# Layer 0's mixture of experts on sorted token tiles instead of on all tokens, with the attention, the values and layer 1 laid out by tokens

**Profiler page.** How to read it: one execution, slowest core, us unless ns; L and a number is a source line. 1 busy time by engine, 2 the same in 40 slices (tenths; PEclk the granted TensorE clock), 3 DMA queues, 4 the chain that set the end, 5 groups by cost and what they waited for, 6 DMA issues and landing times.

```text
span 5429.5 us, 60462 instructions; the slowest of 8 cores (5396.1 to 5429.5 us)
## 1 busy us (share of the span) xinstructions
PE 4625.8 (85%) x19536; PEld 1975.3 (36%) x19928; DVE 1925.2 (35%) x3167; ACT 1055.1 (19%) x1734; POOL 636.6 (12%) x1058
## 2 busy tenths in 40 slices
PE   3799999999999999999999997577777657878786
PEld 0244444444444444444444443222222223333332
DVE  3432332323323234233242112642434136443623
ACT  1110110101101011011010110145455622122120
POOL 2101001011020110201102011022221100000000
PEclk8799999999999999999999998787887778889898
DMA  2321426245272452633625435033331263435353
GB/s 63 51 39 61 76 38 95 40 55 78 36 99 41 51 82 36 83 55 48 88 40 64 69 43 68 4 51 51 54 51 34 54 196 109 129 104 152 91 140 103
DMA packets 175290, 382.70 MB, mean 70 GB/s; under 512 B 20105, under 2 KB 32522, under 8 KB 172050
## 3 DMA queue, kind: packets, MB, share of 16 engines
q0 software_dynamic: 96736, 243.84, 29.0%
q1 hardware_dynamic: 78258, 134.99, 8.7%
HBM read 429.61 MB, written 121.63 MB: 102 GB/s over the span
## 4 chain that ended last, share of the span: by engine, by line
PE 75%; DVE 6%; DMA 6%; issue 5%; ACT 4%; another core or an unknown queue 2%; SPq 1%; POOL 1%; ACTq 0%; DVEq 0%; POOLq 0%
PE pb L535 18%; PE pb L517 18%; PE pb L523 17%; PE pb L1178 7%; PE pb L1229 4%; DMA wu_sb<-wu 3%; ACT expT L864 3%; PE pb L825 2%; PE pb L773 2%; PE pb L847 1%; PE pb L699 1%; DMA pool<-wl 1%; DVE Ss L1291 1%; PE pb L965 1%
## 5 line engine op out<-in xcount | busy, mean ns | idle before, releaser
L517 PE MATMUL pb<-xn,wg_sb 128*128 128x512 bf16 x4512 | 1094.1, 383 | 49.3 <-DMA wu_sb<-wu 43.9
L523 PE MATMUL pb<-xn,wu_sb 128*128 128x512 bf16 x4518 | 1084.4, 380 | 4.7
L535 PE MATMUL pb<-hprime,wd_sb 128*128 128x512 bf16 x4516 | 991.0, 379 | 4.8
L545 ACT ACTIVATE sg<-pb 128x512 f32<-128x512 f32 x576 | 344.0, 597 | 2653.2 <-PE pb L517 2653.2
L566 DVE TENSOR_TENSOR sg<-sg,pb 128x512 f32<-128x512 f32 x512 | 351.8, 687 | 1062.9 <-PE pb L523 1062.9
L517 PEld LDWEIGHTS pb<-xn,wg_sb 128*128 128x128 bf16 x4608 | 452.6, 98 | 608.2 <-issue 75.0
L523 PEld LDWEIGHTS pb<-xn,wu_sb 128*128 128x128 bf16 x4608 | 452.6, 98 | 549.6 <-issue 10.6
L535 PEld LDWEIGHTS pb<-hprime,wd_sb 128*128 128x128 bf16 x4608 | 450.9, 98 | 543.7
L578 DVE COPY eo<-pb 128x512 f32<-128x512 f32 x288 | 199.1, 691 | 788.8 <-PE pb L535 788.8
L864 ACT ACTIVATE expT<-pb,neg 128x512 bf16<-128x512 f32 (+3 forms) x640 | 377.5, 621 | 320.9 <-PE pb L825 208.2
L568 DVE TENSOR_TENSOR hprime<-sg,cbc 128x512 bf16<-128x512 f32 x512 | 354.4, 692 | 54.8 <-DVE sg L566 1.8
(11 more groups left out here) (199 smaller groups left out, 2660.4 us busy)
## 6 DMA issues: line engine op xcount, KB each, us to landing
pool<-wl SPq DMA_DIRECT2D x384, 256.0 KB, 2.7
comb<-eo POOLq DMA_DIRECT2D x288, 256.0 KB, 4.1
wg_sb<-wg POOLq DMA_DIRECT2D x144, 256.0 KB, 4.6
wu_sb<-wu POOLq DMA_DIRECT2D x144, 256.0 KB, 5.4
wd_sb<-wd POOLq DMA_DIRECT2D x9, 4096.0 KB, 36.4
wl<-w POOLq DMA_DIRECT2D x64, 256.0 KB, 4.2
x<-x SPq DMA_DIRECT2D x4, 2048.0 KB, 33.9
xtile<-x SPq DMA_DIRECT2D x4, 2048.0 KB, 18.6
```

What stands on the lines that cost most here:

```text
L517: last = te.matmul(t.pb[q % 2][:], t.wg_sb[mc % 2][:, kc, :], t.xn[:, kc, qs(q)], start=(kc == 0), stop=(kc == 7))
L523: last = te.matmul(t.pb[2 + q % 2][:], t.wu_sb[mc % 2][:, kc, :], t.xn[:, kc, qs(q)], start=(kc == 0), stop=(kc == 7))
L535: last = te.matmul(t.pb[4 + j % 2][:], t.wd_sb[:, mc, hc, :], t.hprime[:, mc, qs(q)], start=(mc == 0), stop=(mc == 15))
L545: a.activation(t.sg[i % 2][:], t.pb[i % 2][:], AF.Silu).then_inc(s["s_sg"], 1)
```

**Starting point.**

- time, median of 3 runs: 5433.23 us (5416.96 to 6133.22)
- profiled execution, its span on the slowest core: 5429.5 us
- spans of the 8 cores: 5396.1 to 5429.5 us
- TensorE busy: 4625.8 us, 85%
- VectorE, ScalarE, GpSimd busy: 35%, 19%, 12%
- read from and written to HBM: 429.61 MB, 121.63 MB

**Computes.**

```python
xn = layernorm(x)                                   # x: 8 x 2048 x 1024
# layer 0: 16 heads, latent kv (rank 256) and q (rank 512), rope on 32 dims
kv_c = rmsnorm(xn @ W_kv) * g_kv;  q_c = xn @ W_q
k = [kv_c @ W_kdec, rope(xn @ W_krope)];  q = [q_c @ W_qdec, rope(q_c @ W_qrope)]
s = (causal_softmax(q k^T / sqrt(96)) @ (kv_c @ W_vdec)) @ W_o
# layer 0: 8 experts, each token uses its best 2, and one shared expert
_, idx = top_k(xn @ gate_w.T + beta, 2);  c = sigmoid(logits) at idx, else 0
eo = (silu(xn @ gate[e]) * (xn @ up[e])) @ down[e]  # 1024 -> 2048 -> 1024, e = 0..7
g = silu(sum_e c[:, e] * eo[e] + shared_expert(xn))
x = x + s * g
# layer 1
xn = layernorm(x);  xt = layernorm(xn) * ln_w + ln_b;  p = xt shifted by one token
K, V = (mixes of xt and p) @ Wk.T, @ Wv.T;  R = sigmoid(mix @ Wr.T)
S = scan over tokens: S = S * sigmoid(decay) + K
s = xn + (R * ((S * exp(first) + K) * V)) @ Wo.T
g = silu(relu(xn @ W1 + b1) @ W2 + b2)              # 1024 -> 4096 -> 1024
x = x + s * g
```

**Change tried.** The program is written anew.

- Layer norm works on rows of tokens, and a transpose on TensorE makes the copy by features. Keys, queries and values go to DRAM and come back by heads.
- The shared expert runs on all tokens. The router then ranks each token's two choices, sorts the 4096 (token, choice) pairs by expert into 39 tiles of 128 slots (each expert's share is rounded up to whole tiles) and writes the token numbers of the slots to DRAM.
- The expert stage goes through the 39 tiles twice, once for each half of the hidden width: 78 visits. The tiles form three streams of 13 that take turns, and each stream keeps its own half expert (gate, up and down, 6 MB in bf16) in SBUF. Weights are fetched by indirect DMA; where the expert is that of the stream's tile before, the indices lie out of bounds, so that nothing is fetched. A visit gathers 128 rows of normed x, transposes them, runs 32 matmuls of 512 columns for gate and up and 16 for down, with the tokens as the stationary operand. The second pass adds to what the first one stored.
- Up, down and the weights of layer 1 are turned into bf16 in DRAM beforehand, by 90 DMAs that run beside the other stages. Gate is turned by the load.
- The attention computes the output by tokens: the exponentials are the stationary operand and 65 columns of values are moving, four matmuls for each block of 512 queries.
- The update of x and layer 1's second matmuls are by tokens too; three quarters of the update run inside layer 1.

The core of the diff; the sections left out are the same kind of rewriting for the other engines.

```diff
-def pe_moe(te, t, s):
-    for e in range(9):
-        if e < 8:
-            for q in range(NQG):
-                te.wait_ge(s["v_ln"], V_LN * (q + 1))
-                if e * NQG + q > 0:
-                    te.wait_ge(s["v_cbc"], e * NQG + q)
-                te.matmul(t.pb[6][:], t.sel[:, e, :], t.c_sb[:, qs(q)],
-                          start=True, stop=True).then_inc(s["p_cbc"], 1)
-        for mc in range(16):
-            n = e * 16 + mc
-            te.wait_ge(s[f"wg{mc % 2}"], 16 * (n // 2 + 1))
-            te.wait_ge(s[f"wu{mc % 2}"], 16 * (n // 2 + 1))
-            for q in range(NQG):
-                i = n * NQG + q
-                te.wait_ge(s["g_ln"], G_LN * (q + 1))
-                if i >= 2:
-                    te.wait_ge(s["s_sg"], i - 1)
-                for kc in range(8):
-                    last = te.matmul(t.pb[q % 2][:], t.wg_sb[mc % 2][:, kc, :],
-                                     t.xn[:, kc, qs(q)], start=(kc == 0), stop=(kc == 7))
-                last.then_inc(s["p_gu"], 1)
-                if i >= 2:
-                    te.wait_ge(s["v_h"], i - 1)
-                for kc in range(8):
-                    last = te.matmul(t.pb[2 + q % 2][:], t.wu_sb[mc % 2][:, kc, :],
-                                     t.xn[:, kc, qs(q)], start=(kc == 0), stop=(kc == 7))
-                last.then_inc(s["p_gu"], 1)
-        te.wait_ge(s["wd"], 16 * (e + 1))
-        for hc in range(8):
-            for q in range(NQG):
-                j = e * 32 + hc * NQG + q
-                if hc == 0:
-                    te.wait_ge(s["v_h"], e * 64 + 60 + q + 1)
-                if j >= 2:
-                    te.wait_ge(s["v_ev"], j - 1)
-                for mc in range(16):
-                    last = te.matmul(t.pb[4 + j % 2][:], t.wd_sb[:, mc, hc, :],
-                                     t.hprime[:, mc, qs(q)], start=(mc == 0), stop=(mc == 15))
-                last.then_inc(s["p_dn"], 1)
...
-def pool_moe(g, t, s, aps, dram):
-    for e in range(9):
-        for mc in range(16):
-            n = e * 16 + mc
-            if n >= 2:
-                g.wait_ge(s["p_gu"], 8 * (n - 1))
-            g.dma_start(out=t.wg_sb[mc % 2][:], in_=aps["wg"][e, mc]).then_inc(s[f"wg{mc % 2}"], 16)
-            g.dma_start(out=t.wu_sb[mc % 2][:], in_=aps["wu"][e, mc]).then_inc(s[f"wu{mc % 2}"], 16)
-            if mc == 1:
-                if e == 0:
-                    g.wait_ge(s["v_ln"], V_LN * NQG)
-                else:
-                    g.wait_ge(s["p_dn"], 32 * e)
-                g.dma_start(out=t.wd_sb[:], in_=aps["wd"][e]).then_inc(s["wd"], 16)
-        for k in range(32):
-            j = e * 32 + k
-            g.wait_ge(s["v_ev"], j + 1)
-            g.dma_start(out=dram["comb"][:, k // NQG, qs(k % NQG)], in_=t.eo[j % 2][:],
-                        accum_op=(ALU.bypass if e == 0 else ALU.add)).then_inc(s[f"acc{j % 2}"], 16)
...
+def pool_cv(g, s, aps, dram, k):
+
+    if k >= 2:
+        g.wait_ge(s[f"cv{k % 2}"], 16 * (k // 2))
+    if k < 64:
+        hf, b = k // 32, k % 32
+        e, which, half = b // 4, (b // 2) % 2, b % 2
+        r = ((e * 2 + hf) * 2 + half) * 128
+        r2 = (e * 2 + half) * 128
+        src, dst = (aps["eut"], dram[f"ut{hf}"]) if which == 0 else (aps["edt"], dram[f"dt{hf}"])
+        src, dst = src[r:r + 128, :], dst[r2:r2 + 128, :]
...
+def pe_att(te, t, s):
+    te.wait_ge(s["vl"], 64)
+    te.wait_ge(s["s_yd"], 32)
+
+    def score(u):
+        h, g, kt = UNITS[u]
+        if g == 0 and kt == 0:
+            te.wait_ge(s[f"kq{h % 2}_ux"], 96 * (h // 2 + 1))
+        if u >= 2:
+            te.wait_ge(s["s_ex"], u - 1)
+        q0 = max(512 * g, 128 * kt)
+        n = 512 * (g + 1) - q0
+        te.matmul(t.pb[4 + u % 2][:, 0:n], t.kh[h % 2][:, tk(kt)], t.qh[h % 2][:, q0:q0 + n],
+                  start=True, stop=True).then_inc(s["p_sc"], 1)
+
+    def av(u):
+        h, g, kt = UNITS[u]
+        G = 4 * h + g
+        if DIAG[u]:
+            te.wait_ge(s["v_mk"], NDIAG[u])
+        te.wait_ge(s["s_ex"], u + 1)
+        if kt == 0 and G >= 2:
+            te.wait_ge(s["v_ao"], G - 1)
+        j0 = max(0, kt - 4 * g)
+        for j in range(j0, 4):
+            last = te.matmul(t.pb[6 + G % 2][:, 65 * j:65 * j + 65],
+                             t.eT[u % 4][:, tk(j - j0)], t.V[:, kt, 65 * h:65 * h + 65],
+                             start=(kt == 0 and j == 0), stop=(kt == 4 * g + j),
+                             skip_group_check=True)
+        last.then_inc(s["p_av"], 1)
+
+    for u in range(640):
+        score(u)
+        if u >= 2:
+            av(u - 2)
...
+def visit(v):
+    hf, r, st = v // NJ, (v % NJ) // 3, v % 3
+    return hf, st, 13 * st + r
+
+
+def pool_w(g, t, s, aps, dram, w, piece):
+    hf, st, j = visit(w)
+    ix = bass.IndirectOffsetOnAxis
+    if piece < 2:
+        if w >= 3:
+            g.wait_ge(s["p_u"], 64 + 2 * (w - 3) + piece + 1)
+        for kh in range(2):
+            c = 2 * piece + kh
+            g.indirect_dma_start(out=t.wg[st][:, c, :, :].rearrange("p a b -> p (a b)"), out_offset=None,
+                                 in_=aps["egt"], in_offset=ix(ap=t.idxg[:, j:j + 1], axis=0),
+                                 element_offset=(hf * 4 + c) * 128 * 2048,
+                                 bounds_check=t.r8191, oob_is_err=False
+                                 ).then_inc(s[f"ew{piece}_{st}"], 16)
+        g.indirect_dma_start(out=t.wu[st][:, piece, :, :].rearrange("p a b -> p (a b)"), out_offset=None,
+                             in_=dram[f"ut{hf}"], in_offset=ix(ap=t.idxu[:, j:j + 1], axis=0),
+                             element_offset=piece * 128 * 4096,
+                             bounds_check=t.r2047, oob_is_err=False
+                             ).then_inc(s[f"ew{piece}_{st}"], 16)
+    else:
+        if w >= 3:
+            g.wait_ge(s["p_ed"], w - 2)
+        for half in range(2):
+            g.indirect_dma_start(out=t.wdn[st][:, half, :, :].rearrange("p a b -> p (a b)"), out_offset=None,
+                                 in_=dram[f"dt{hf}"], in_offset=ix(ap=t.idxu[:, j:j + 1], axis=0),
+                                 element_offset=half * 128 * 4096,
+                                 bounds_check=t.r2047, oob_is_err=False
...
+def pool_exp(g, t, s, aps, dram, k):
+    wait_cv(g, s, 64)
+    g.wait_ge(s["tos"], 32)
+    g.wait_ge(s["xst0_w"], 128)
+    g.wait_ge(s["xst1_w"], 128)
+    g.wait_ge(s["p_av"], 640)
+    g.wait_ge(s["v_ao"], 64)
+    for w in range(3):
+        pool_x(g, t, s, dram, w)
+    for w in range(3, NV + 1):
+        if w < NV:
+            pool_w(g, t, s, aps, dram, w, 0)
+            pool_x(g, t, s, dram, w)
+            pool_w(g, t, s, aps, dram, w, 1)
+        if w > 3:
+            pool_w(g, t, s, aps, dram, w - 1, 2)
+        if w % 3 == 0 and k < NCV:
+            pool_cv(g, s, aps, dram, k)
+            k += 1
+    while k < NCV:
+        pool_cv(g, s, aps, dram, k)
+        k += 1
...
+def pe_exp(te, t, s):
+    te.wait_ge(s["v_ao"], 64)
+    te.wait_ge(s["v_route"], R_P)
+
+    def xt(v):
+        te.wait_ge(s[f"wgu{v % 3}_xg"], XGBASE[v % 3] + 16 * (v // 3 + 1))
+        if v > 0:
+            te.wait_ge(s["s_ext"], v)
+        for k in range(8):
+            last = te.transpose(bb(t.pb[4])[:, tk(k)], t.xg[v % 3][:, tk(k)], t.idb[:])
+        last.then_inc(s["p_ext"], 1)
+
+    def gu(v, sub):
+        st = v % 3
+        k = 3 * v + sub
+        b = 2 * (k % 2)
+        te.wait_ge(s[f"ew{sub}_{st}"], 48 * (v // 3 + 1))
+        if sub == 0:
+            te.wait_ge(s["s_ext"], v + 1)
+            if v > 0:
+                te.wait_ge(s["v_t"], 64 + 2 * v)
+        elif v >= 2:
+            y_done(te, s, v - 2)
+        for kc in range(8):
+            last = te.matmul(t.pb[b][:], t.xT[v % 2][:, kc, :],
+                             t.wg[st][:, 2 * sub + kc // 4, kc % 4, :],
+                             start=(kc == 0), stop=(kc == 7))
+        last.then_inc(s["p_g"], 1)
+        if sub == 0 and v > 0:
+            te.wait_ge(s["v_h"], 64 + 2 * v)
+        for kc in range(8):
+            last = te.matmul(t.pb[b + 1][:], t.xT[v % 2][:, kc, :], t.wu[st][:, sub, kc, :],
+                             start=(kc == 0), stop=(kc == 7))
+        last.then_inc(s["p_u"], 1)
+
+    def down(v):
+        st = v % 3
+        k = 3 * (v + 1) + 2
+        b = 2 * (k % 2)
+        te.wait_ge(s[f"ew2_{st}"], 32 * (v // 3 + 1))
+        te.wait_ge(s["s_eht"], v + 1)
+        if v + 1 < NV:
+            te.wait_ge(s["v_h"], 64 + 2 * (v + 1) + 1)
+        else:
+            te.wait_ge(s["v_h"], 64 + 2 * v + 2)
+        for half in range(2):
+            for ic in range(8):
+                last = te.matmul(t.pb[b + half][:], t.hT[v % 2][:, ic, :],
+                                 t.wdn[st][:, ic // 4, ic % 4, cs(half)],
+                                 start=(ic == 0), stop=(ic == 7))
+        last.then_inc(s["p_ed"], 1)
+
+    def ht(v):
+        te.wait_ge(s["v_h"], 64 + 2 * v + 2)
```

(170 more changed lines are left out.)

2484 lines of the change are left out of this document (1380 added, 1104 removed).

**Forecast.** TensorE was taken to bound the kernel where the change acts, routed matmuls falling from 12288 to 3744. Stage terms of 200, 376, 520, 960, 350 and 950 us summed to 3356; predicted 3350 us, range 3020 to 3750.

**After the run.** New time over old: 0.690, so faster.

The kernel after took 3729.96 and 3757.88 us in its undisturbed runs (3808.49 at most in four), against 5416.96 to 5433.23 us before: a ratio of 0.690, 95% interval 0.684 to 0.697. In some executions of either kernel the cores of one die ran at a lower clock and the time was longer; they are left out of every ratio here. The prediction was 3350 us, with a range of 3020 to 3750 us.

The account below looks back on a forecast made before the run.

Parts of the forecast that it names:

- the attention, forecast at 520 us: Attention stage: exponentials keep ScalarE busy 377.5 us, projections leave the stage, TensorE stays near ScalarE's pace; 520 us, possibly 430 or 650.
- Shared expert and router: Stage after the latents: 1536 matmuls at 0.232 us are 356 us, with the router 376 us.
- Latents: Layer norm and latents: about 640 matmuls and a chain over VectorE and ScalarE, 200 us.
- Routed experts: The 78 visits: 3744 matmuls at 0.232 us are 869 us, with 1248 transposes for about 90: 960 us.
- stalls for weights: Routed experts: some 20 half-expert fetches of some 55 us queue as three streams change together; 350 us added, possibly 100 or 650.
- Update and layer 1: Last stage: took 910 us before; part of the update now lies in it, waits between chunks shrink: 950 us.
- The strongest way to be slower: Expert visits: indirect loads cost full price even out of bounds, 4290 us instead of 1310, about 6340 in all; slower: chance 0.02.

**Why the prediction was right on the cause and wrong on the time.**

**What made the kernel faster.** The main cause is the number of expert matmuls. The change runs each token through its two chosen experts in tiles of 128 tokens, 3744 matmuls of 512 columns instead of 12288. The kernel before with six of its nine experts left out took 3343 us instead of 5431, 348 us for each expert, and at that price the dropped matmuls are worth 1936 us; the measured gain is about 1680 us. The stages without experts moved by only 103 us in sum (2218 to 2115). The prediction had this right, with 0.232 us for each matmul.

**Step that failed: the attention, forecast at 520 us, took 825.** The sum priced the attention by TensorE and ScalarE alone and left out the 32 DMAs beside it that turn half of the up and down weights into bf16 in DRAM. Two of them are always outstanding, and in the middle of the pause they kept the core's 16 DMA engines busy for 98.2% of the time. The loads of keys and queries share those engines, and the issue of one of them was stuck for 342.93 us, until the last conversions ended; TensorE stood for 323.0 us. Without that pause the attention took 502 us, near the 520 of the term, but in part by luck: the term took TensorE's granted clock as 0.78, as in that stage before, and it was 0.50. TensorE was then busy for 418 us and ScalarE for 383 us, so that TensorE and not ScalarE had the more work. With the same conversions held back until the attention had got further, the pause was 29.8 us, the attention 537 to 558 us, and the whole kernel 3439 to 3456 us instead of 3730 to 3758. With the slot table and the attention output moved in large packets, holding the conversions back was the only difference between 3687 to 3730 us and 3464 to 3471 us. That shows the cause. The weights of the first three visits, which are loaded just ahead of the conversions, have a smaller part in it: where the held-back conversions left a pause, of 30 to 39 us on cores 4 to 7, these loads ran beside it. Two narrower reasons fell: with the 4992 four-byte packets of the slot table made into 128 the time did not move (3728 to 3751 us), and with the attention output stored in large packets too it was still 3687 to 3730 us.

The Trainium skill, "DMA: Bandwidth & Descriptors", section "Queues, rings and completion order", states that each DMA engine takes turns between the queues that have work, and stays with one for a whole packet. The trace agrees in part. From 950 to 1230 us, within the pause, the queue of the conversions moved 1401 packets and the other one, with the 4-byte packets of the slot table, 2941: two for one and not one for one. With the table and the attention output in large packets it was about one for one, 1435 to 1572 packets from 930 to 1230 us on one core. The packets of the conversions' queue then took 3.1 us of an engine each (93.5% of 16 engines' 300 us). By turns of that length a head's loads, 192 packets of 4 KB or 12 for each engine, would take some 38 us; this is an estimate. The last of them took 115.6 us from issue to landing, with loads and a store of the same queue ahead of them. Whether turns explain all of that is open.

**Shared expert and router: forecast 376 us, took 436.** The 1536 matmuls took 335 us, less than forecast. The term lacked the same contention: four loads of values stand in the queue ahead of the stores of the down results, their issue took 94.58 us, and TensorE waited 100.6 us. With nearly all conversions left out their issue took 2.90 us, this pause was gone, and the kernel took 3351 and 3395 us.

**Latents: forecast 200 us, took 342.** The term was a guess without a row behind it: 640 matmuls at 0.232 us are 148 us, which left 52 us for all the rest. TensorE alone was busy for 194 us, at a granted clock of 0.83. Conversions explain some 36 us (without nearly all of them the stage ended at 302 to 311 us instead of 333 to 354); the rest are the stage's own waits, among them 59.6 us for normalized tiles of VectorE, and no run took them apart.

**Routed experts: forecast 960 us and 350 us of stalls for weights, took 1177.** The stalls were oversized. A half expert was priced at 55 us from one load of 4 MB in 36.4 us, and the fetches of the three streams were expected to queue. On core 5 TensorE waited 2.7 us for all that precedes its expert matmuls, and 127.2 us for gathered rows, which travel in the same queue as the weights. Its work took 1046 us, not 960, at a granted clock of 0.81 where the experts had 0.98 before: waits of 131 us instead of 350 and 86 us more of work make the -133. That is the split of a core whose clock was low. On core 3, at 0.93, the work took 950 us, as forecast, and the waits 255 us: 122.1 for gathered rows, 64.2 for hidden values of VectorE, the rest mostly in short gaps for which the profile shows no cause. Either way no core waited for a weight, so the reason given for the 350 us was wrong, and the waits that came had others. Gathering the rows ahead of the same visit's first weight piece changed nothing (3719 to 3744 us), so what exactly delays the rows is open.

**Update and layer 1: forecast 950 us, took 948.** The reasons given hold too: TensorE's work rose from 704 to 829 us with a part of the update in it, and its idle time fell from 206 to 119 us.

In sum: latents +142, shared expert +60, attention +305, routed experts -133, layer 1 -2, together +372 us, from 3356 to 3728. The time fell at the very edge of the range, 3750 us, one undisturbed run inside and one above. That it came so near is luck: the attention's 825 us lie far outside the 430 to 650 that the range allowed it, and the routed experts, 133 us under their term, hid a part of this. The range's own upper bounds, 650 for the attention and 650 for the stalls, would have made 3786 us and not 3750. The strongest way to be slower, that every visit pays for its weights whether its indices are in bounds or not, did not occur: 1177 us for 78 visits is 15 us each, and in that time GpSimd's queue moved 154.95 MB, where 78 full fetches of 6 MB would be 468.

**What to carry to other kernels.**

Price every DMA that a change puts beside a stage as work of that stage, even when no engine waits for it: add its bytes to the DMA engines' share, and look at which of the stage's own loads share them. A bulk transfer with two always outstanding can keep a short load from landing until it has ended. Tie such background transfers to the progress of the stage that they run beside (one wait on a semaphore was worth 300 us here), so that a late load also stops what delays it.

When sparsity removes matmuls, price the gain with the dense kernel's cost for each of them, and then compare the sparse stage with it: here the stages of the experts gained 1598 us where the dropped matmuls were worth 1936. A stage that did not get longer can still hide a loss, as the attention, 825 us after some 950 before, hid 323 us.

**What the runs showed of the hardware.**

- The granted clock of TensorE was 0.50, the lower of its two levels (1.2 GHz), from 800 us to the end of the attention, and TensorE was busy for 87 to 88 of each 100 us after the pause; before, with wider attention matmuls and projections among them, that stage had 0.78. From 700 to 800 us, mostly down matmuls of 512 columns, it had 0.91; from 800 to 900 us, with a score matmul and up to four matmuls of 65 columns in turn and TensorE 75% busy, it had 0.50.
- Issue of a DMA can itself block: a load's issue on SyncE took 342.93 us beside the conversions, where its median is 0.45.
- 4992 packets of 4 bytes landed in 9.7 us with no large transfer beside them, in 51.7 and 60.0 us where they were issued beside 24 indirect loads of weights, in 80 to 89 us beside these and the first spaced conversions, and in 316 to 373 us beside conversions without a gap.
- An indirect DMA whose indices are all out of bounds still costs GpSimd its issue: the 312 issues for gate weights took 0.98 to 1.05 us each, fetching or not. All 624 weight pieces made 618 us of GpSimd time, and TensorE never waited for one.
- On one chip cores 4 to 7 took 3644 to 3727 us and cores 0 to 3 only 3487 to 3539 at the same mean clock (0.81 to 0.82; the run with the slot table in 128 packets), where in the kernel before on that chip all eight lay within 16 to 55 us of each other. The experts took 1050 us on core 0 and 1218 us on core 7. The cause was not looked for.
